# VectorE's 32 state-space units as straight-line code, the other engines' as loops

### What is the reference?

```python
x = x + 0.5 * _L0_ffn_ref(_layernorm(x), ...)        # 32 experts, top 2
x = x + _L0_attn_ref(_layernorm(x), ...)             # two layers of:
    dt, Bm, Cm = jnp.split(dbl, [DT_RANK, DT_RANK + D_STATE], axis=-1)
    dA = jnp.exp(dt[..., None] * A)
    dBu = (dt * xc)[..., None] * Bm[:, :, None, :]
    def step(h, inp):
        dA_t, dBu_t, C_t = inp
        h = dA_t * h + dBu_t
        y = jnp.einsum('ben,bn->be', h, C_t)
        return (h, y)
x = x + 0.5 * _L0_ffn_ref(_layernorm(x), ...)
```

### What was edited?

VectorE's program writes all 32 units out one after another, with the unit's number as a constant. The instructions that compute, their order and the values waited for are the same. The programs of SyncE, ScalarE, TensorE and GpSimd keep `units` with its two loops.

```diff
@@ -1449,7 +1449,8 @@
                 statistics(1)
                 aggregate(1)
                 start(pieces)
-                units(dve.Fori, body)
+                for u in range(NU):
+                    body(u, u % 2, u // NSEQ)
                 gate(NU - 1, 1)
```

### Where does the old version spend its time?

How to read it: one execution, slowest core, us unless ns; L and a number is a source line. 1 busy time by engine, 2 the same in 40 slices (tenths; PEclk the granted TensorE clock), 3 DMA queues, 4 the chain that set the end, 5 groups by cost and what they waited for, 6 DMA issues and landing times. The chain is left out here.

```text
span 2984.2 us, 42447 instructions
## 1 busy us (share of the span) xinstructions
PE 2134.4 (72%) x11440; PEld 1512.6 (51%) x11440; DVE 2158.0 (72%) x3886; ACT 1583.2 (53%) x2423; POOL 2292.2 (77%) x1431
## 2 busy tenths in 40 slices
PE   2319999138888888888888878888788422199990
PEld 2206777115555555555555555555555422177770
DVE  6622222529999999999999999999999788312214
ACT  2313333247677776777777677676776244133330
POOL 3764666419999999999999999999999637646661
PEclk9999999668999999999999998999989755599995
DMA  8524444536665556665566655565555422034445
GB/s 310 192 75 115 111 110 106 163 114 172 179 174 175 177 172 181 177 176 178 170 183 176 180 165 169 176 175 173 171 168 178 129 96 88 26 101 110 108 98 175
DMA packets 330645, 452.90 MB, mean 152 GB/s; under 512 B 47585, under 2 KB 171154, under 8 KB 328289
## 3 DMA queue, kind: packets, MB, share of 16 engines
q1 hardware_dynamic: 297120, 420.75, 48.4%
q0 software_dynamic: 30720, 24.63, 3.1%
q10 hardware_dynamic: 2688, 6.29, 0.6%
HBM read 375.18 MB, written 88.83 MB: 155 GB/s over the span
## 5 line engine op out<-in xcount | busy, mean ns | idle before, releaser
L1501 POOL TENSOR_TENSOR Hst<-Hst,Cb 128x1024 f32<-128x1024 f32 x512 | 1197.7, 2365 | 29.5 <-DVE Hst L1430 23.6
L1430 DVE TENSOR_TENSOR_SCAN Hst<-dA,DBX 128x512 f32<-128x512 f32 x768 | 892.5, 1205 | 8.8 <-ACT dA L1361 8.8
L1633 PE MATMUL Y_a<-ident,Hst 128*128 128x128 f32 x4096 | 545.9, 288 | 95.8 <-POOL Hst L1501 95.5
L780 POOL DMA_INDIRECT y_rows<-ye,rows_out x320 | 392.6, 1227 | 260.4 <-DVE ye L754 180.1
L1633 PEld LDWEIGHTS Y_a<-ident,Hst 128*128 128x128 f32 x4096 | 486.4, 148 | 197.0 <-POOL Hst L1501 116.9
L1424 DVE TENSOR_TENSOR DBX<-DTX,Bb 128x512 f32<-128x512 f32 x768 | 489.5, 685 | 44.7 <-ACT DTX L1310 32.1
L1361 ACT ACTIVATE dA<-dt,lt 128x511 f32<-128x511 f32 x768 | 488.9, 709 | 12.0 <-ACT dblT L1275 10.8
L725 ACT ACTIVATE hT<-H,b 128x615 f32<-128x615 f32 x256 | 198.1, 774 | 386.4 <-PE H L705 384.3
L568 POOL DMA_INDIRECT xe_slots<-xn,sidx x256 | 256.1, 1000 | 175.6 <-issue 118.6
L1317 ACT ACTIVATE DBX<-dt,lt 128x512 f32<-128x512 f32 x256 | 177.1, 692 | 295.6 <-DVE Hst L1430 295.6
L741 DVE COPY xeT<-XT 128x615 f32<-128x615 f32 x64 | 51.1, 799 | 372.0 <-PE XT L677 372.0
(11 more groups left out here) (150 smaller groups left out, 2696.5 us busy)
## 6 DMA issues: line engine op xcount, KB each, us to landing
Cb<-bc_rows SPq DMA_DIRECT2D x512, 256.0 KB, 3.8
Bb<-bc_rows SPq DMA_DIRECT2D x384, 256.0 KB, 3.4
w<-in_w SPq DMA_DIRECT2D x128, 256.0 KB, 4.0
Bs<-bc_rows SPq DMA_DIRECT2D x128, 256.0 KB, 5.3
xe_slots<-empty SPq DMA_DIRECT2D x10, 1983.4 KB, 18.3
xe<-xe_slots SPq DMA_DIRECT2D x64, 258.0 KB
yk<-y_rows SPq DMA_DIRECT2D x32, 512.0 KB, 5.3
y_rows<-zeros SPq DMA_DIRECT2D x8, 1024.0 KB, 8.6
```

What stands on the lines that cost most here:

```text
L780: nc.gpsimd.indirect_dma_start(out=y_rows, in_=ye[0:n, q, s, :], in_offset=None, out_offset=bass.IndirectOffsetOnAxis(ap=rows_out[0:n, q, ...
L1430: v_.tensor_tensor_scan(H[:, n % RH, h, :], dA[:, m % RA, h, :], DBX[:, h, :], 0.0, ALU.mult, ALU.add).then_inc(scanned, 1)
L1501: g_.tensor_tensor(H[:, n % RH], H[:, n % RH], Cb[:, s, :].unsqueeze(1).to_broadcast([P, EH, L]), ALU.mult).then_inc(h_times_c, 1)
L1633: ins = mm(Y[:, t, h * P:(h + 1) * P], H[:, n % RH, h, t * P:(t + 1) * P], ident[:], is_transpose=True, start=False, stop=(n == NST - 1 an ...
```

### What were the times without the change?

| what | us |
|---|---|
| median of 3 runs | 2985.54 (2980.55 to 2987.49) |
| the profiled execution's own time | 2985.98 |
| its span | 2984.2 |
| VectorE busy (share of the span) | 2158.0 (72%) |
| GpSimd busy | 2292.2 (77%) |
| TensorE busy | 2134.4 (72%) |
| ScalarE busy | 1583.2 (53%) |

### Did it help?

Change in run time: -0.44%.

| | before | after |
|---|---|---|
| median, us | 2984.49 (2980.55 to 2987.49, 6 runs) | 2970.55 (2966.62 to 2976.46, 6 runs) |
| ratio | 1 | 0.9956, 95% interval 0.9943 to 0.9968 |
| span of the profiled execution, us | 2984.2 | 2969.2 |
| instructions that ran in it | 42447 | 41053 |
| VectorE busy, us | 2158.0 | 2156.3 |

What follows compares the result with a forecast made beforehand. The prediction took VectorE to bound the kernel between 784 and 2306 us and subtracted only the second loop's five pauses: 2985.5 - 12.6 = 2972.9 us. It forecast 2973 us, with a range of 2965 to 2986 us.

Steps and rivals of the forecast that it cites:

- All 12.6 us of pauses come off the end, as everything waits for VectorE there: Second loop of the stage VectorE bounds: its five idle pauses vanish and the whole 12.6 us shortens the kernel.
- Only the second loop pays, so the cost depends on where the code lies: VectorE's two loops: each has five branches back, only the second pauses, 12.6 us together; no fixed price of a branch.
- Register work and waits on computed values cost nothing that shows: VectorE's looped units: looped and straight-line windows differ by only 0.26 us, so no gain was counted for this.
- The twenty more written-out units, 1.7 times the twelve of before, do not pause VectorE: Fetching added straight-line code costs nothing; the opposite case was 2.4 us per added unit, 48 us, for about 3021 us.
- The store loop of the last stage has 6.6 us of the same pauses, in seven places, and may gain or lose: Program behind the stage moves too; the store loop's 6.6 us of pauses in seven places may vanish or double.

### Why was the prediction right, and where it missed?

**The main cause.** Writing out VectorE's units wins because it does away with five branches back at which VectorE had to fetch its own code again. In the kernel before it stood idle at each branch back of the loop in the second layer, 2.17 to 2.90 us, 12.6 us in all; in the kernel after these pauses are gone, and the kernel is 13.9 us faster. That looping as such is not the price was shown by keeping the loops of both layers and shifting them with semaphore increments that nothing waits for: with 36 of them ahead of the first unit there was no pause and the kernel took 2971.43 us against 2982.32 for the kernel before, timed beside it; with 100 both loops paused, ten times and 25.8 us, and it took 3003.56 us against 2984.68; with 195 the pauses moved from the second loop to the first and the time stayed (2984.85 us against 2984.68).

**"All 12.6 us of pauses come off the end, as everything waits for VectorE there": right.** VectorE was busy 107.4 to 107.6 us of 108 in this stage where no pause fell, and the stage shrank by 15.4 us, from 1692.50 to 1677.12, while VectorE's busy time fell by only 1.7 us over the whole span. The forecast gain was 12.6 us and the measured one 13.9; the term that the forecast lacked is the register work, further below.

**"Only the second loop pays, so the cost depends on where the code lies": right, and now shown.** With layer 1 alone written out the kernel took 2968.51 us against 2984.68, the whole gain; with layer 0 alone written out it took 2985.28 us, no gain, and the five pauses stayed. Each of the two loops is 318 instructions of VectorE's compiled program. The nine starts of such a loop that were seen, counted in instructions from the program's beginning, sort by the start modulo 128: free at 75, 84, 106 and 120 (starts 1739, 980, 1898, 1016), paying at 11, 23, 36, 39 and 56 (starts 1803, 1175, 2596, 1703, 1080). That is what one expects if the code comes in blocks of 128 instructions and the loop is free while it touches three of them and pays when it touches four. The number of blocks touched is a reading: the offset of the program's start isn't in the profile. It is consistent with all nine starts; seven of them were known when it was made, and two (1016 and 1739) were forecast by it. Modulo 64 does not do: 1016 is free and 1080, exactly 64 further, pays. That code is fetched again is read from the packets of the instruction queue: 83 before, 71 after although VectorE's program is 1786 instructions longer, 57 with both loops free and 107 with both paying. About five packets go with each pause; when each packet came the profile does not tell.

The Trainium skill (Runtime: NRT & Kernel Launch, Instruction fetch mechanics) says that a taken branch whose target is outside the part of the program being held forces a fetch before execution can go on. The runs agree, at 2.1 to 2.9 us a time. The same section gives the fetch as blocks of 256 instructions, two of them held; by that, for any offset of the program's start that fits the kernel before, the loop left with layer 0 written out and both loops behind 100 increments should have been free of pauses, and all three paid. The measurement decides: between two kernels without pauses, 893 more instructions were 7 more packets.

**"Register work and waits on computed values cost nothing that shows": wrong.** This is the step that failed, and it is the 3 us that the sum lacked. The prediction set the window of 108 us in a loop, 107.36 us busy, beside the written-out one at 107.62 and dismissed the 0.26 us; but such a window holds two units, and there were twelve looped pairs: 12 x 0.26 = 3.1 us. In the traces it sits at one place in each unit, the scan that waits for ScalarE's `dA`: 0.32 us in a looped unit, 0.19 in a written-out one, so 24 x 0.13 = 3.1 us. The timeline of the kernel before, near 877 us (start us, us, engine, line, operation):

```profile
876.57 1.32 ACT L1361 ACTIVATE dA<-dt,lt 128x511 f32<-128x511 f32 x2
...
878.10 1.22 DVE L1430 TENSOR_TENSOR_SCAN Hst<-dA,DBX 128x512 f32<-128x512 f32 x1 [0.32 <-ACT dA L1361]
```

and the same place in the kernel after:

```profile
877.10 1.32 ACT L1361 ACTIVATE dA<-dt,lt 128x511 f32<-128x511 f32 x2
...
878.50 1.22 DVE L1430 TENSOR_TENSOR_SCAN Hst<-dA,DBX 128x512 f32<-128x512 f32 x1 [0.19 <-ACT dA L1361]
```

ScalarE ends at 877.89 and the scan starts 0.21 us later; in the kernel after it ends at 878.42 and the scan starts 0.08 us later. In the kernel before two register operations of VectorE's queue ran in between, for the value of the next wait, which the source puts behind the wait for `dA`. That line's instructions from 877 to 879 us (ns min/median/max, first and last start), and then in the whole kernel:

```profile
L1429 DVEq FUSED_REGOPS  x1: 57/57/57, 878.0 to 878.0; - x1
L1429 DVEq ALU_OP  x1: 40/40/40, 878.1 to 878.1; - x1
```

```profile
L1429 DVEq FUSED_REGOPS  x288: 57/57/64, 775.7 to 2255.9; - x144
L1429 DVEq ALU_OP  x288: 40/40/40, 776.1 to 2256.0; - x144
```

The kernel after has only `EVENT_SEMAPHORE` there. Nearly all of these operations are hidden, as VectorE's scans follow each other without a gap; the ones right behind a wait that is still open are not. With both loops kept and shifted by the 36 increments, and the wait for `dA` moved behind the register work, the `dA` waits fell from 8.8 to 6.5 us, near the 5.8 of the written-out program, and the stage took 1677.8 us where it took 1679.2 with the shift alone. The timed runs, 2970.41 against 2971.43 us, are too near each other to show it.

**"The twenty more written-out units, 1.7 times the twelve of before, do not pause VectorE": right.** No pause shows in the 32 written-out units, although their program is 1750 instructions longer than that of the looped kernel with 36 increments and took 14 more packets.

**"The store loop of the last stage has 6.6 us of the same pauses, in seven places, and may gain or lose": misread, and of no weight.** The 6.6 us count the same loop in the first stage, ahead of the change, with 1.7 us in four places. The last stage alone, before and after:

```profile
DVE xo L848 <- issue: 4.9, 3, 2.4
```

```profile
DVE xo L848 <- issue: 1.6, 1, 1.6
```

These 3.3 us did not come off the end: what follows the state-space stage took 620.1 and 619.8 us. Nor do they behave as the pauses of the branch back. Between the two kernels with 36 increments, whose last stage lies at the same place, they were 3.4 and 4.8 us, and both kernels took 57 instruction packets.

### What carries over to other kernels?

When an engine that bounds a stage stands idle with no releaser once in each pass of a loop, at the branch back, look at where the loop's code lies before unrolling: 36 idle instructions ahead of it won as much here (ratio 0.9957) as 1786 more instructions (0.9956), and any later edit ahead of the loop can bring the pauses back (1.0058 with 100 instructions more). In a loop whose waits compare with computed values, put the wait that is really open last, behind the register work for the others. Small differences between two windows are to be multiplied by how often they recur before they are called nothing.

### What did the hardware show that was not expected?

- The same loop, unchanged, costs nothing or 2.1 to 2.9 us at each branch back, according to where its code starts; the start modulo 128 instructions sorts all nine starts seen. It was 12.6 us for five branches, and twice that when both loops lay badly.
- A paused branch back goes with about five more instruction packets; a free one of the same loop goes with none.
- Pauses can cost more than their own length: with 100 increments ahead, pauses grew by 13.2 us and the waits for `dA` behind them by 4.1 us.
- With layer 0 alone written out, a `dA` wait in each pass of the other loop grew from 0.32 to 0.67 us, from the first pass on. The cause is open.

The loops of the other engines were not moved, so whether any of them pays, and whether it would matter beside VectorE, is left open.
